# A new front end in one block: token lists by matmul and gathers for an MoE and attention layer

## The chip, the cores and the metric

The kernel runs on one core of one Trainium2 chip. TensorE (PE) multiplies, VectorE (DVE), ScalarE (ACT) and GpSimd (POOL) do the rest, and SyncE (SP) issues most transfers. The metric is the device time of one execution in microseconds; lower is better.

## The reference

A batch of 8 x 512 tokens of width 256 is normalised. The normalised rows go two ways, and both results are added to the input.

```python
xn = _layernorm(x)                                   # 4096 rows of 256
x = x + attention(xn, qkv_w, out_w, bias_p, bias_a, rope_freqs) + ffn(xn, Wg, w1, w2)

# ffn: 16 experts of width 1024, at most C = 256 tokens each
gate = softmax(xr @ Wg); idx = argmax(gate)
onehot = one_hot(idx, E)
loc = sum((cumsum(onehot) - 1) * onehot)             # place of a token in its expert's list
dispatched[idx, loc] = xr                            # where loc < C
h = relu(einsum('ecm,emf->ecf', dispatched, w1))
expert_out = einsum('ecf,efm->ecm', h, w2)
combined = expert_out[idx, min(loc, C - 1)] * (gate[idx] * (loc < C))

# attention: 16 heads of 64, rotary q and k, softmax of scores * SCALE + kb
kb = -max(bias_p, 0.01) * log1p(max(bias_a, 0.01) * dist)
```

## The kernel before

All products of weights and rows, and those of attention, are made of three fp16 matmuls: each fp32 operand is scaled by a power of two and split into a high half (the fp16 rounding) and a low half (what the rounding leaves), and hi·hi, hi·lo and lo·hi are added in PSUM. The program has three blocks, one behind the other; between two blocks all engines meet.

`prepare` loads x in eight batches (SP), normalises it (bn_stats, L350 on VectorE, a quarter of the tiles at L261 on GpSimd), turns each batch on TensorE (L478) and makes the router's logits in fp32 (L463). The turned batch is split and stored to `xt_dram` for attention. VectorE then builds one-hot rows (L409 to L414), TensorE adds them up along partitions (L488, L489), and VectorE turns that into each token's place by a running sum over the 32 tiles in five doubling steps (L417 to L437). GpSimd scatters each of 32 tiles of normalised fp32 rows to `slots_dram` with one indirect transfer (L118): 24 in this block, eight in the next. Meanwhile TensorE turns the attention weights (L502), ScalarE and VectorE split them. ScalarE makes 16 logarithm strips of 128x896 for the attention bias, and ScalarE and VectorE scale them.

`experts` runs over 16 experts, two buffers each. In expert e TensorE multiplies the rows with w1 (L786, 48 matmuls of 128x256), turns the next expert's rows (L766, four), and multiplies with w2 (L801, 48 matmuls). ScalarE takes squares of the weights of expert e+2 (L659), from which the scale comes, makes w2's high half of e+1 (L638), relu and the high half of hidden values (L645), the rows' high half (L651), and rows_out (L665), which copies the result and signals `o_sb`. VectorE makes w1's high half (L709), the four low halves of 128x1024 (L719), the hidden low halves (L728) and the rows' low half (L724). SP loads w1 of e+2 (L126) when w1's low half of e is made, the rows (L607), and w2 of e+2 (L129). GpSimd's queue stores the result (L624). All orders are written out by hand in each engine's program: an engine does its instructions in that order, and one that waits holds up what stands behind it. TensorE's rows_out of e also waits for `o_sb` of e-1.

`attention` runs over eight batches with four head groups each and takes nearly 1030 us. It reads the turned x (L961), the split weights, the strips and the experts' rows, which it gathers with GpSimd (L1023). The context parts are turned by a DMA (L957).

## Time and profile before

| | |
|---|---|
| runs | 1388.92, 1393.96, 1400.49 us |
| median | 1393.96 us |
| profiled execution | 1396.31 us, span 1394.6 us |
| mean granted clock of TensorE | 0.931 |
| PE, DVE, ACT, POOL busy | 89%, 81%, 74%, 50% |
| first expert matmul | 135.57 us |
| last expert matmul | 315.25 us |
| attention's first matmul | 321.63 us |

How the rows are read. A row of the view by stretches has the stretch, its length, the busy time of PE, PEld (weight loads of TensorE), DVE, ACT and POOL, each with the number of instructions, then the granted clock (1 is full speed), the busy share of the DMA engines and GB/s. A row of a group has line, engine, operation, output<-input, shapes and count, then busy us and mean ns of one, then the idle time ahead of it and what ended it. A row of the timeline has start, duration, engine, line and operation; SPq is SyncE's queue, and in brackets stands the idle time before the instruction. A row of one line or one tile has the count, the shortest, median and longest duration in ns, and the first and last start. Under it, for transfers, stands the time from issue to landing.

### The profile page before, as it was taken

How to read it: one execution, taken by the hardware profiler on the slowest of the kernel's cores; microseconds unless marked ns; L12 is line 12 of the kernel's file. 1: busy time of each engine (PE TensorE's matmuls, PEld its weight loads, DVE VectorE, ACT ScalarE, POOL GpSimd, SP SyncE). 2: the span in 40 equal slices, each digit the busy share in tenths (PEclk: the TensorE clock that was granted, in tenths of full speed). 3: DMA queues.
4: the chain of work that ended last, by engine and by line, in shares of the span. 5: the costliest groups of instructions: out<-in, count | busy, mean ns of one | idle time of the engine just before them, and what ended most of it. 6: DMA issues, size and time to landing. Idle time of an engine off the chain costs nothing.

```text
span 1394.6 us, 33951 instructions
## 1 busy us (share of the span) xinstructions
PE 1243.3 (89%) x13412; PEld 943.8 (68%) x13412; DVE 1128.8 (81%) x2198; ACT 1037.6 (74%) x1891; POOL 704.0 (50%) x536
## 2 busy tenths in 40 slices
PE   5631999996799999999999999999999999999985
PEld 5621888892477777767677777766777776767654
DVE  6865999982388888888888888878888888888875
ACT  3765888861488888878778788878887887878763
POOL 3053000001676657657666666667676666657500
PEclk7565999996699999999999999999999999999997
DMA  8526677730544334534544533454356335335521
GB/s 273 211 73 227 212 237 242 237 107 8 151 103 126 92 92 145 125 94 120 166 105 101 145 100 92 112 140 115 109 137 147 95 92 145 100 93 126 134 60 46
DMA packets 172685, 182.47 MB, mean 131 GB/s; under 512 B 78066, under 2 KB 150783, under 8 KB 172528
## 3 DMA queue, kind: packets, MB, share of 16 engines
q1 hardware_dynamic: 160256, 160.03, 41.0%
q0 software_dynamic: 4352, 12.41, 2.3%
q10 hardware_dynamic: 7920, 7.87, 2.0%
q8 instruction: 106, 1.74, 0.5%
q14 instruction: 51, 0.42, 0.1%
HBM read 109.12 MB, written 54.56 MB: 117 GB/s over the span
## 4 chain that ended last, share of the span: by engine, by line
PE 60%; DMA 6%; DVE 5%; ACT 3%; issue 3%; SPq 0%; DVEq 0%; ACTq 0%
PE ps_t L1296 14%; PE ps_x L1252 12%; PE ps_o L1312 10%; PE ps_s L1285 7%; PE ps_x L1272 7%; PE ps_s L1286 6%; DMA ot<-ctx_parts 5%; PE ps_x L1262 4%; ACT pt_hi L1065 2%; DVE ctx_parts L1168 2%; DVE yacc L1176 1%; DVE neg L1190 1%; DMA kswap<-qk_dram 1%; ACT prob L1089 0%; DVE ctxt L1158 0%
## 5 line engine op out<-in xcount | busy, mean ns | idle before, releaser
L1147 DVE SCALAR_TENSOR_TENSOR pt_lo<-ps_t,pt_hi 128x1024 f16<-128x1024 f32 x256 | 312.9, 1222 | 143.6 <-ACT pt_hi L1065 143.3
L1089 ACT ACTIVATE prob<-neg,neg_max 128x512 f32<-128x512 f32 x512 | 362.9, 713 | 9.9 <-DVE neg_max L1190 9.9
L1190 DVE CUSTOM_DVE_ANT_0 neg<-ps_s,strips,score_scale 128x512 f32<-128x512 f32 x512 | 361.8, 744 | 5.2 <-PE ps_s L1286 5.1
L1065 ACT ACTIVATE pt_hi<-ps_t 128x1024 f16<-128x1024 f32 x256 | 262.3, 1024 | 114.1 <-PE ps_t L1296 114.1
L1296 PE MATMUL ps_t<-ident,prob 128*128 128x128 f32 x2048 | 271.1, 274 | 4.6 <-ACT prob L1089 4.2
L1008 POOL TENSOR_TENSOR parts<-rot,parts 128x1024 f16<-128x1024 f32 x62 | 132.3, 2135 | 270.1 <-ACT parts L1060 270.1
L1296 PEld LDWEIGHTS ps_t<-ident,prob 128*128 128x128 f32 x2048 | 236.4, 142 | 39.8 <-issue 11.2
L1312 PE MATMUL ps_o<-val_hi,pt_hi 128*128 128x64 f16 x2048 | 206.8, 193 | 15.2 <-DVE ctxt L1158 13.5
L1312 PE MATMUL ps_o<-val_lo,pt_hi 128*128 128x64 f16 x2048 | 206.8, 193 | 0.0
L1312 PE MATMUL ps_o<-val_hi,pt_lo 128*128 128x64 f16 x2048 | 206.8, 193 | 0.0
L1285 PE MATMUL ps_s<-qk 128*128 128x512 f16 x512 | 196.0, 383 | 6.9 <-DVE neg_max L1190 2.9
L1312 PEld LDWEIGHTS ps_o<-val_hi,pt_hi 128*128 128x128 f16 x2048 | 184.7, 98 | 17.9 <-DVE ctxt L1158 16.1
L1286 PE MATMUL ps_s<-kswap,qk 128*128 128x512 f16 x512 | 195.4, 382 | 0.0
L1312 PEld LDWEIGHTS ps_o<-val_lo,pt_hi 128*128 128x128 f16 x2048 | 182.1, 98 | 2.9
L1312 PEld LDWEIGHTS ps_o<-val_hi,pt_lo 128*128 128x128 f16 x2048 | 182.2, 98 | 0.0
L1252 PE MATMUL ps_x<-xcur,wqkv_hi 128*128 128x512 f16 x512 | 162.3, 400 | 10.9 <-PEq L533 6.1
L1272 PE MATMUL ps_x<-wout_hi,ot 128*128 128x256 f16 x512 | 99.1, 281 | 23.5 <-DMA ot<-ctx_parts 22.6
L996 POOL TENSOR_TENSOR rot<-proj,cos 128x512 f32<-128x512 f32 x62 | 79.0, 1274 | 74.6 <-ACT proj L1051 43.9
L1051 ACT COPY proj<-ps_x 128x512 f32<-128x512 f32 x124 | 72.8, 587 | 47.2 <-PE ps_x L1252 47.2
L1252 PEld LDWEIGHTS ps_x<-xcur,wqkv_hi 128*128 128x128 f16 x512 | 51.1, 101 | 80.3 <-issue 14.0
L1262 PE MATMUL ps_x<-wqkv_hi,xcur 128*128 128x256 f16 x512 | 99.4, 282 | 4.9 <-DVE val_lo L1133 4.2
L1252 PE MATMUL ps_x<-xcur,wqkv_lo 128*128 128x512 f16 x256 | 102.5, 400 | 0.0
(184 smaller groups left out, 2553.5 us busy)
## 6 DMA issues: line engine op xcount, KB each, us to landing
raw<-in_L_ffn_w_dram SPq DMA_DIRECT2D x32, 1024.0 KB, 7.1
qk_dram<-parts SPq DMA_DIRECT2D x128, 256.0 KB
qk<-qk_dram SPq DMA_DIRECT2D x32, 1024.0 KB, 5.3
kswap<-qk_dram SPq DMA_DIRECT2D x64, 256.0 KB, 6.5
xa<-in_L_attn_x_dram SPq DMA_DIRECT2D x8, 512.0 KB, 6.4
xt_dram<-xth SPq DMA_DIRECT2D x8, 512.0 KB, 5.1
slots_dram<-zeros SPq DMA_DIRECT2D x4, 1024.0 KB, 8.3
xa<-slots_dram SPq DMA_DIRECT2D x16, 256.0 KB, 5.3
```

The source lines that it names most:

```text
L1008: nc.gpsimd.tensor_tensor(parts[:, w, 1], rot[:, w], parts[:, w, 0], ALU.subtract).then_inc(parts_lo, 1)
L1065: nc.scalar.activation(pt[0][:, (l - 1) % 2].rearrange("p q k c -> p q (k c)"), ps_t[l % 2][:], ACT.Copy, scale=P_SCALE).then_inc(turned_h ...
L1089: nc.scalar.activation(prob[:, l % 2, q, :], neg[:, l % 2, q, :], ACT.Exp, bias=neg_max[:, 2 * (l % 2) + q:2 * (l % 2) + q + 1], scale=-1. ...
L1147: nc.vector.scalar_tensor_tensor(out=pt[1][:, (l - 1) % 2].rearrange("p q k c -> p q (k c)"), in0=ps_t[l % 2][:], scalar=P_SCALE, in1=pt[0 ...
L1190: nc.vector.tensor_tensor_reduce(neg[:, l % 2, q, :], ps_s[q][:], strips[:, h, start:start + S], score_scale[:, 0:1], 3.0e38, ALU.add, ALU ...
L1252: last = nc.tensor.matmul(ps_x[:], wt[a][:, kt, c:c + P], xcur[:, x, kt, :], start=(m == 0), stop=(m == 3 * KT - 1))
L1262: last = nc.tensor.matmul(ps_x[:, i * M:(i + 1) * M], xcur[:, x, kt, t:t + P], wt[a][:, kt, c:c + HG * D], start=(m == 0), stop=(m == 3 * ...
L1272: last = nc.tensor.matmul(ps_x[:, i * M:(i + 1) * M], ot[:, x, kt, t:t + P], wot[a][:, 2 * g + kt, :], start=(m == 0), stop=(m == 5))
L1285: nc.tensor.matmul(ps_s[q][:], qk[:, j % 2, 0, k // 2, t:t + P], qk[:, j % 2, 1, k // 2, :], start=True, stop=False)
L1286: nc.tensor.matmul(ps_s[q][:], qk[:, j % 2, 0, k // 2, t:t + P], kswap[:, j % 2, k // 2, :], start=False, stop=True).then_inc(scored, 1)
L1296: last = nc.tensor.transpose(ps_t[l % 2][:, q, kt * P:(kt + 1) * P], prob[:, (l - 1) % 2, q, kt * P:(kt + 1) * P], ident[:])
L1312: last = nc.tensor.matmul(ps_o[:, c:c + D], pt[x][:, l % 2, q, kt, :], val[a][:, l2 // 8 % 4, kt, hd:hd + D], start=(m == 0), stop=(m == 3 ...
```

## The change

`prepare` and `experts` become one block, `front`. What it does:

- The rows are kept as fp16 halves side by side in `xhl_dram` (4096 rows of 512). ScalarE makes the high half from xa, GpSimd the low half (`low`). There is no turned copy in memory; attention loads its x with a DMA that turns it.
- Places come from TensorE: the one-hot rows by `before`, plus the tiles' totals by `earlier`, summed in one PSUM bank. Then for each tile VectorE compares a row of 256 numbers with the token's place (`lists`), and two matmuls of that with the one-hot rows, weighted by row number and tile number (`named`), give for each slot of each expert the number of the token that is in it (`chosen`).
- GpSimd gathers the rows of an expert by these numbers, two indirect transfers per expert, and SP turns them with two DMAs.
- GpSimd also does the angles, the cosines, the split of the attention weights in eight pieces of 128x1024 (`split_piece`), and the scaling of the 16 strips (`weigh`). SP turns each piece with a DMA (`turn_piece`). The weights' layout changes with it; the number of matmuls in attention is the same.
- ScalarE makes one logarithm strip per expert, and the scales of the attention weights come in expert 0 (`weight_scales` on VectorE).
- The experts' result is stored on SP's queue instead of GpSimd's.

```diff
-def scatter(nc, slots_dram, scatter_to, xa, t):
-
-    return nc.gpsimd.indirect_dma_start(
-        slots_dram[:, :], bass.IndirectOffsetOnAxis(ap=scatter_to[:, t:t + 1], axis=0), xa[:, t, :], None,
-        bounds_check=E * C - 1, oob_is_err=False)
...
+            def turn(e):
+                r = e % 2
+                sp.wait_ge(ld_rows[r], 32 * (e // 2 + 1))
+                wait(sp, h_ps, 4 * e - 4)
+                for t in range(CT):
+                    sp.dma_start_transpose(dt[:, r, :, :, t * P:(t + 1) * P].rearrange("p a k c -> p (a k) c"),
+                                           rows[:, r, t, :]).then_inc(d_turned[r], 16)
...
+            turn(0)
+            for e in range(E):
+                r = e % 2
+                if e + 2 < E:
+                    sp.wait_ge(w1_lo, 2 * e + 2)
+                    load_expert(sp, raw, 0, w1, w2, e + 2, r, ld_we[r][0])
+                    sp.wait_ge(w2_lo, 2 * e + 2)
+                    load_expert(sp, raw, 1, w1, w2, e + 2, r, ld_we[r][1])
+                if e + 1 < E:
+                    turn(e + 1)
...
+                if 2 <= e < 2 + PIECES // 2:
+                    turn_piece(2 * e - 4)
+                    turn_piece(2 * e - 3)
+                sp.wait_ge(o_sb, e + 1)
+                sp.dma_start(eo_v[e], eo[:, r]).then_inc(o_stored[r], 16)
...
+            def low(b):
+                pool.wait_ge(x_hi, b + 1)
+                pl.tensor_tensor(xhl[:, b % RING, :, 1, :], xa[:, b * TPB:(b + 1) * TPB, :], xhl[:, b % RING, :, 0, :],
+                                 ALU.subtract).then_inc(x_lo, 1)
+
+            def gather(e):
+                r = e % 2
+                if e == 0:
+                    pool.wait_ge(chosen_ready, CT)
+                    for b in range(NB - RING, NB):
+                        pool.wait_ge(xhl_stored[b % RING], stored(b))
+                wait(pool, d_turned[r], 32 * (e // 2))
+                for t in range(CT):
+                    pl.indirect_dma_start(rows[:, r, t, :], None, xhl_dram[:, :],
+                                          bass.IndirectOffsetOnAxis(ap=chosen[:, t, e:e + 1], axis=0),
+                                          bounds_check=TOK - 1, oob_is_err=False).then_inc(ld_rows[r], 16)
...
+                pl.tensor_scalar(src, src, scale[:, which:which + 1], None, ALU.mult).then_inc(piece_hi, 1)
+                pool.wait_ge(piece_hi, 2 * i + 1)
+                pl.tensor_copy(hi, src).then_inc(piece_hi, 1)
+                pool.wait_ge(piece_hi, 2 * i + 2)
+                pl.tensor_tensor(lo, src, hi, ALU.subtract).then_inc(piece_lo, 1)
+
+            def weigh(i):
+                h = LN_ORDER[i]
+                pool.wait_ge(ln_ready, i + 1)
+                pl.tensor_scalar(strips[:, h, :], strips[:, h, :], coef[:, h:h + 1], None, ALU.mult).then_inc(strips_ready, 1)
...
+            gather(0)
+            gather(1)
+            angles()
+            pool.wait_ge(scale_ready, 1)
+            pool.wait_ge(coef_ready, 1)
+            done = 0
+            for e in range(E):
+                if e + 2 < E:
+                    gather(e + 2)
+                if 1 <= e < 1 + PIECES // 2:
+                    split_piece(2 * e - 2)
+                    split_piece(2 * e - 1)
+                if e == 4:
+                    cosines()
+                if e >= 5:
+                    while done <= e - 1:
+                        weigh(done)
+                        done += 1
...
+                for t in range(NT):
+                    if t >= LISTS:
+                        dve.wait_ge(list_used, t - LISTS + 1)
+                    nc.vector.tensor_scalar(lists[:, t % LISTS, :], iota_c[:], col[:, 4, t:t + 1], None, ALU.is_equal).then_inc(list_ready, 1)
+                dve.wait_ge(list_used, NT)
...
+            for t in range(NT):
+                pe.wait_ge(list_ready, t + 1)
+                for i in range(CT):
+                    last = nc.tensor.matmul(psi[i], lists[:, t % LISTS, i * P:(i + 1) * P], named[:, t].rearrange("p v e -> p (v e)"),
+                                            start=(t == 0), stop=(t == NT - 1))
+                last.then_inc(list_used, 1)
...
-                sp.dma_start(xcur[:].rearrange("p h k s -> p (h k s)"), xt_dram[b]).then_inc(x_loaded, 16)
+                sp.dma_start_transpose(xcur[:].rearrange("p h k s -> p (h k) s"), xhl_dram[b * S:(b + 1) * S, :]).then_inc(x_loaded, 16)
```

How the instructions move, at three places. First SyncE in the expert loop. Before, one expert (of many alike) reads: w1 load, rows, w2 load.

```order
L126 DMA raw<-in_L_ffn_w_dram 128x2x1024 [waits w1_lo]
L607 DMA xa<-slots_dram 128x2x256 [waits d_ps]
L129 DMA raw<-in_L_ffn_w_dram 128x8x256 [waits w2_lo]
L126 DMA raw<-in_L_ffn_w_dram 128x2x1024 [waits w1_lo]
L607 DMA xa<-slots_dram 128x2x256 [waits d_ps]
```

Now, on the same engine, from expert 2 on. L107 and L110 are the w1 and w2 loads, L258 the turns of the next expert's rows, L267 the turns of two weight pieces (in experts 2 to 5 only), L305 the store of the result:

```order
L107 DMA raw<-in_L_ffn_w_dram 128x2x1024 [waits w1_lo]
L110 DMA raw<-in_L_ffn_w_dram 128x8x256 [waits w2_lo]
L258 DMA_TRANSPOSE xa<-xa 128x4x128 [waits h_ps,ld_rows1]
L258 DMA_TRANSPOSE xa<-xa 128x4x128
L267 DMA_TRANSPOSE wqkv<-xcur 128x16x128 [waits piece_lo]
L267 DMA_TRANSPOSE wqkv<-xa 128x16x128 [waits piece_lo]
L305 DMA expert_dram<-xa 128x2x256 [waits o_sb]
L107 DMA raw<-in_L_ffn_w_dram 128x2x1024 [waits w1_lo]
```

The store, which waits for the result of expert e, now stands ahead of both loads of the next turn of the loop; before it was on GpSimd's queue. Second, GpSimd. Before, its part of the same stretch is the last scatters and 16 stores:

```order
L617 MEMSET ones_e 128x128
L118 DMA slots_dram<-xa,scatter_to 4096x256 x8
L624 DMA expert_dram<-xa 128x2x256 [waits o_sb] x16
L533 UNCONDITIONAL_BRANCH [waits o_stored1,o_stored0]
L987 UNCONDITIONAL_BRANCH [waits barrier_Pool_Activation_PE_DVE_SP_gather]
```

Now one turn of its loop with two weight pieces (L337 are gathers, L368 the scaling, L370 the high half, L372 the low half of a piece):

```order
L337 DMA xa<-xhl_dram,chosen 128x512 [waits d_turned0]
L337 DMA xa<-xhl_dram,chosen 128x512
L368 TENSOR_SCALAR strips<-strips,scale 128x1024 [waits piece_turned0]
L370 CAST xcur<-strips 128x4x256 [waits piece_hi]
L372 TENSOR_TENSOR xcur<-strips,xcur 128x4x256 [waits piece_hi]
L368 TENSOR_SCALAR strips<-strips,scale 128x1024 [waits piece_turned1]
L370 CAST xa<-strips 128x4x256 [waits piece_hi]
L372 TENSOR_TENSOR xa<-strips,xa 128x4x256 [waits piece_hi]
L337 DMA xa<-xhl_dram,chosen 128x512 [waits d_turned1]
```

The next gathers stand behind six elementwise operations. Third, VectorE between the places and expert 0 after the change: the list operations (L643), the indices (L646, L647), and the low halves of expert 0's weights (L610):

```order
L639 TENSOR_REDUCE col<-xa 128x32 [waits chain_a]
L643 TENSOR_SCALAR wlo<-iota_c,col 128x256 [waits chain_a]
L643 TENSOR_SCALAR wlo<-iota_c,col 128x256 x15
L643 TENSOR_SCALAR wlo<-iota_c,col 128x256 [waits list_used] x16
L646 COPY col<-psx 128x32 [waits list_used]
L647 SCALAR_TENSOR_TENSOR chosen<-col 128x16 [waits chain_a]
L646 COPY col<-psx 128x32
L647 SCALAR_TENSOR_TENSOR chosen<-col 128x16 [waits chain_a]
L610 SCALAR_TENSOR_TENSOR wlo<-raw,scale_e,whi 128x1024 [waits w1_hi]
```

The second half of the list operations waits until TensorE has used a buffer of the ring of 16, and the low halves stand behind them.

## Rows read from the trace of the kernel before

**Rows 1.** The trace by stretch: span, then busy time of PE, PEld, DVE, ACT, POOL

```profile
...
56.84:78.50 21.66, 5.80 (x29) 5.01 (x28) 18.84 (x52) 18.93 (x21) 0.00 (x0) 0.58 0.01 4
...
110.00:135.57 25.57, 2.26 (x8) 1.74 (x9) 14.29 (x27) 16.31 (x18) 9.35 (x10) 0.50 0.70 241
135.57:315.50 179.93, 179.61 (x1624) 159.13 (x1624) 165.13 (x303) 138.34 (x180) 10.82 (x15) 0.99 0.61 207
...
```

**Rows 2.** Timeline of VectorE, 66 to 80 us: start, duration, operation

```profile
...
66.69 0.43 DVE L414 CAST onehot<-rt 128x512 f16<-128x512 f32 x1
...
78.28 0.19 DVE L437 TENSOR_TENSOR gate<-col 128x32 f32<-128x32 f32 x1
...
```

**Rows 3.** Groups of instructions of GpSimd, 78 to 135 us

```profile
...
L118 POOL DMA_INDIRECT slots_dram<-xa,scatter_to x32 | 32.7, 1023 | 44.9 <-DVE gate L437 35.2 <-issue 9.7
...
```

**Rows 4.** Timeline, where the experts start

```profile
...
135.57 0.59 PE L786 MATMUL psh<-xa,whi 128*128 128x256 f16 x2 [1.49 <-DVE xa L724]
...
```

**Rows 5.** Groups of instructions in the expert loop, 135 to 316 us

```profile
...
L801 PE MATMUL pso<-whi,xa 128*128 128x256 f16 x512 | 87.4, 273 | 0.0
...
L719 DVE SCALAR_TENSOR_TENSOR wlo<-raw,scale_e,whi 128x1024 f16<-128x1024 f32 x60 | 74.2, 1278 | 0.0
...
L659 ACT ACTIVATE junk_e<-raw 128x2048 f32<-128x2048 f32 x28 | 53.8, 1921 | 1.9 <-DMA raw<-in_L_ffn_w_dram 0.7
...
L709 DVE TENSOR_SCALAR whi<-raw,scale_e 128x2048 f16<-128x2048 f32 x15 | 19.3, 1286 | 0.5
...
L724 DVE TENSOR_TENSOR xa<-psd,xa 128x512 f16<-128x512 f32 x16 | 10.9, 682 | 4.4 <-ACT xa L651 4.4
...
```

**Rows 6.** Timeline of TensorE, SyncE and ScalarE, 266 to 281 us

```profile
...
266.80 0.27 PE L801 MATMUL pso<-whi,xa 128*128 128x256 f16 x1
266.91 0.27 PE L801 MATMUL pso<-wlo,xa 128*128 128x256 f16 x1
...
269.86 0.37 SPq L126 DMA_DIRECT2D raw<-in_L_ffn_w_dram  x1
...
271.91 0.69 ACT L665 ACTIVATE xa<-pso,un_e 128x512 f32<-128x512 f32 x1 [0.60 <-PE pso L801]
272.25 0.37 SPq L129 DMA_DIRECT2D raw<-in_L_ffn_w_dram  x1
...
280.91 0.37 SPq L126 DMA_DIRECT2D raw<-in_L_ffn_w_dram  x1
...
```

**Rows 7.** Groups of instructions of TensorE, 21.9 to 57 us

```profile
...
L463 PE MATMUL psg<-wg_sb,xt 128*128 128x16 f32 x112 | 24.0, 367 | 0.0
...
```

**Rows 8.** Tile got, the gathers of attention

```profile
...
DMA to landing us min/median/max: 4.1/4.5/6.7
```

**Rows 9.** Line L957, the turns by DMA in attention

```profile
...
L957 SPq DMA_TRANSPOSE ot<-ctx_parts x32: 1332/2062/5309, 414.2 to 1380.5; - x32
...
DMA to landing us min/median/max: 3.6/4.1/8.6
```

**Rows 10.** Tile rot, GpSimd's operations in attention: min, median, max ns

```profile
...
L996 POOL TENSOR_TENSOR rot<-proj,cos x62: 1256/1272/1290, 344.5 to 1294.2; 128x512 f32<-128x512 f32 x62
...
L1008 POOL TENSOR_TENSOR parts<-rot,parts x62: 2122/2136/2145, 365.8 to 1314.7; 128x1024 f16<-128x1024 f32 x62
...
```

**Rows 11.** Line L261, GpSimd's share of the normalisation

```profile
...
L261 POOL TENSOR_SCALAR xa<-xa,moments,sd x8: 1284/1344/1404, 12.3 to 42.9; 128x256 f32<-128x256 f32 x8
...
```

**Rows 12.** Line L1168, a VectorE operation of attention with two inputs

```profile
...
L1168 DVE SCALAR_TENSOR_TENSOR ctx_parts<-ctxt,ctx_parts x64: 680/683/1722, 398.5 to 1379.7; 128x512 f16<-128x512 f32 x64
...
```

**Rows 13.** Line L129, the loads of w2

```profile
...
DMA to landing us min/median/max: 7.0/7.9/8.3
```

**Rows 14.** Timeline, from the last expert matmul to attention's first

```profile
...
315.25 0.27 PE L801 MATMUL pso<-whi,xa 128*128 128x256 f16 x1
...
321.63 0.59 PE L1252 MATMUL ps_x<-xcur,wqkv_hi 128*128 128x512 f16 x1 [6.11 <-PEq L533]
```

**Rows 15.** DMA issues by group: count, KB each, median us to landing

```profile
...
xcur<-xt_dram SPq DMA_DIRECT2D x8, 512.0 KB, 4.3
...
```

More of the change, by code:

```diff
@@ L275, in deviations, with squares @@
                 nc.scalar.activation(sd[:, 0, tiles], moments[:, tiles, 1], ACT.Sqrt, bias=eps[:, 0:1]).then_inc(sd_ready, 1)
+            def squares(e):
+                r = e % 2
+                wait(act, n2_ready, e - 1)
+                for w in range(2):
+                    act.wait_ge(ld_we[r][w], 16 * (e // 2) + 16)
+                    if e == 0 and w == 0:
+                        act.wait_ge(numbers_ready, 4)
+                    wait(act, sq_done, 2 * e + w)
+                    if e == 1 and w == 0:
+                        act.wait_ge(sq_w, 4)
+                    nc.scalar.activation(junk[:], raw[:, r, w, :], ACT.Square, accum_out=wsq[:, r, w:w + 1]).then_inc(sq_done, 1)
@@ L769, in norms, with logits_of @@
-            def norms(n, r):
-                e = 2 * n + r
+            def logits_of(b):
+                pe.wait_ge(xt_32, b + 1)
+                for t in range(TPB):
+                    n = b * TPB + t
+                    for k in range(KT):
+                        last = nc.tensor.matmul(psl[:, n * E:(n + 1) * E], xt32[:, b % 2, k, t * P:(t + 1) * P],
+                                                wg_sb[:, k, :], start=(k == 0), stop=(k == KT - 1))
+                last.then_inc(logits_ready, 1)
@@ new lines, in _ @@
+            logits_of(NB - 1)
+            pe.wait_ge(onehot_ready, 1)
+            pe.wait_ge(masks_ready, 5)
+            for q in range(4):
+                nc.tensor.matmul(psn[:, 8 + q:9 + q], onehot[:, q * P:(q + 1) * P], onesh[:, 0:1], start=True, stop=True).then_inc(totals_ps, 1)
+            nc.tensor.matmul(psc, before[:], onehot, start=True, stop=False)
+            pe.wait_ge(totals_ready, 1)
+            for q in range(4):
+                last = nc.tensor.matmul(psc, totals[:, q, :], earlier[:, q, :], start=False, stop=(q == 3))
@@ new lines, in _ @@
+            last.then_inc(places_ready, 1)
+            pe.wait_ge(named_ready, 2)
+            for t in range(NT):
[4 more added lines that the diff above has]
+                last.then_inc(list_used, 1)
+            norms(1)
+            for e in range(E):
+                hidden(e)
+                if e == 0:
+                    pe.wait_ge(sq_w, 4)
+                    pe.wait_ge(scaling, 2 * SCALING)
+                    nc.tensor.matmul(psn[:, 4:8], ones[:], wsq_w[:], start=True, stop=True).then_inc(n2_w_ready, 1)
+                rows_out(e)
+                if e + 2 < E:
+                    if e == 0:
+                        pe.wait_ge(scale_ready, 1)
+                    norms(e + 2)
```

887 lines of the change are left out of this document (397 added, 490 removed).

## The prediction

> **What bounds it now.** I read the clock and span first, then the engines by stretch [rows 1]. Until 135.57 us TensorE waits: it is busy 5.80 of 21.66 us while VectorE works out the places, and 2.26 of 25.57 us before the experts. Then it runs 179.61 of 179.93 us at clock 0.99. The place chain stands in [rows 2]: one-hot at 66.69, last place operation at 78.28. Behind it GpSimd scatters 32 tiles one at a time, 32.7 us busy and 9.7 us of issue gaps [rows 3], and the rows come back through a load and a turn before the first expert matmul at 135.57 [rows 4]. In the loop I read the groups [rows 5]: (315.50 − 135.57)/16 = 11.25 us an expert. TensorE starts a matmul every 0.11 us (266.80, 266.91 in [rows 6]), so 96 of them take 10.5. VectorE is busy 165.13/16 = 10.3 us an expert and nearly back to back, ScalarE 8.6. Both are within 1 to 3 us of the pacer, so what is added to the loop is not free. Attention's matmuls, vector and scalar work are unchanged.
>
> **The sum**, against the profiled execution (1396.31 us, span 1394.6, 2.35 above the 1393.96 median).
>
> 1. *Start of the experts, 135.57 to 87: −48.6.* Logits take 24.0 us for 112 matmuls [rows 7] and end about 56, as now. One-hot needs five 128x512 operations of about 0.7 behind them: 60. The two name products, the totals and the five count matmuls: 63.5. Multiply and reduce: 65. The 32 list operations of 128x256 lie between the 0.19 of a 128x32 and the 0.43 of a 128x512 [rows 2]. I take 0.3 with the gap, since 256 columns stand midway: 9.6 us, to 75. Copies and indices 1: 76. Two gathers, the first 1.02 of issue and 0.3 of gap as L118 [rows 3], the second landing in 4.5 like attention's [rows 8]: 82 to 83. Two row turns, 1.33 to 2.06 each on the queue, landing 4.1 after issue [rows 9]: 87. With lists at 0.19 or 0.43 and turns at 1.3 or 5.3 the start lies between 83 and 99.
>
> 2. *Floor of an expert: −8.6.* Row transposes leave TensorE, L724 (0.68) leaves VectorE, the cast of rows leaves ScalarE [rows 5]. 10.5 for 96 matmuls and 0.2 for the norms give 10.7 against 11.25, sixteen times. Bounds: 0, where VectorE still paces (the pitch of 11.05 in [rows 6] less 0.68 is 10.4, which says no), and −9.
>
> 3. *Expert 0: +6.5.* VectorE gets 18 small operations for the projection scales, 0.2 each: 3.7. The angles on GpSimd run beside it: 3 for shared-port waits. Bounds 0 and +10.
>
> 4. *Four experts with two weight pieces each: +20.* A piece is three GpSimd operations of 128x1024. Their price is unseen for one input. The nearest rows of its width are L1008, 2.12 to 2.15 with two inputs [rows 10], of its kind L261, 1.28 for 256 columns [rows 11]. I take 2.13 for each of the three, as the width matches: 12.8 us an expert. VectorE's L719 (four times 1.28) reads two tensors in SBUF, and L709 one. L1168, which also reads two, takes 680 ns alone and up to 1722 [rows 12], so it can wait 1.04 us for one GpSimd operation. I let 3.5 of the five wait a whole 2.13, in the 0.7 of the time that GpSimd is busy: 5.2, and +5 on 10.7 an expert, 15.7 in all. Zero is one end. The other is five whole waits, 10.7 an expert, +42. The Trainium skill (SBUF — State Buffer, section "Who interferes with whom") states that such an overlap blocks the later instruction fully, not partly. The trace agrees for two-input operations; by that rule taken strictly the end of +42 is the value. I stay below it since L1168's median of 683 beside a half-busy GpSimd shows most overlaps missed.
> On the one-input price the skill speaks for the change: GPSIMD Engine Reference, section "Engine selection", calls one-input operations roughly line-rate there. By it the sum would be about 10 lower; L261's row says otherwise, at 5 ns a column for two arithmetic steps.
>
> 5. *Expert 5: +3.5.* GpSimd does cosines (L996: 1.27) and five strips of 896 columns in a row, some 1.9 each by L1008: 11 us of exposure at the rate above (5.2 for 12.8), less the slack. Bounds 0 and +10.
>
> 6. *Order on the sync queue: +15.* The expert's store moves from GpSimd's queue to SP's, ahead of both next weight loads. Now the w1 load goes at 269.86, the w2 load at 272.25, while the rows_out of the expert before ends at 272.6 [rows 6]. After the change both are issued behind the store, which waits for rows_out. Then a cycle closes: store and two issues 1.5, w2 landing 7.9 [rows 13], one Square 1.92 and its read-out 0.2, rows_out 0.7: 12.2 us from one rows_out to the next. It is above 10.7. On queue behind the waiting store are also both row turns of the next expert. 1.5 an expert for the last ten: +15. For experts 1 to 4 the 15.7 hide it. Bounds: 0, if w2 lands sooner than 6.4, and +30, if two loads issued together need 9.4. The Ln on ScalarE (0.9 an expert) fits while the loads land.
>
> 7. *End: +2.* Today 6.1 us pass between the last expert matmul and attention's first [rows 14]. The last store, last logarithm, last strip and the turned x come behind it now: 0 to 4. Attention's x loads turned by DMA cost nothing: the old load lands 4.3 us after issue [rows 15], a turn 4.1. Turning qkv and out weights on TensorE disappears inside step 1.
>
> Sum: −48.6 − 8.6 + 6.5 + 20 + 3.5 + 15 + 2 = −10.2. 1396.3 − 10.2 − 2.35 gives **1384 us**. Its own range, 1370 to 1400.
>
> **Rivals.**
>
> *Side work hidden.* GpSimd's port waits fall into VectorE's slack and the w2 loads land in time. What is left is −48.6 − 8.6 + 3.7 + 2: 1343 us (1340 to 1369). For it: VectorE has 0.3 us an expert of slack, ScalarE 2.6, and L1168's median. Against it: L719 lies back to back. The first nine experts show it.
>
> *GpSimd paces the loop (ends slower).* The gather for expert e+2 stands on GpSimd's queue behind the split pieces of the experts before, so when a piece takes longer the rows come late and TensorE waits. L261's rate, 1.28 for 256 columns [rows 11], makes a 128x1024 one-input operation 5.1. A piece is then 12.3 and an iteration with two gathers 27. From the scales ready at 101, 14 us into expert 0 (5.3 of hidden matmuls, then VectorE's work): 4 × 27, then 26 for cosines and five strips, 8 for gather and turn, and eight experts of 12: 339 against 315.5 now. With the end +2 that is +25.5: 1420 us. Each further microsecond per operation is worth 20. It decides from 3.3 us an operation, and is slower than before from 3.8. Against it: L261 does two arithmetic steps, the split one.
>
> *Port lock in full.* Step 4 at +42: 1406 us (1400 to 1412). For it the maximum of L1168; against it the median.
>
> *The start gains less or the loads take longer.* Lists at 0.43, turns at 5.3 as when a load is ahead of them [rows 9], or w2 landing 1.2 later in all ten: +12, 1396 us (1385 to 1408). In this form the change does not bring the start it describes. The scatter rows speak against a start later than 99, since 42 us of them go whatever else happens.
>
> **Chances.** Forecast 0.40, side work hidden 0.22, GpSimd paces 0.13, lock in full 0.12, late start or loads 0.13. About 1%, 13.9 us, is what a measurement tells from no change: faster is below 1380, slower above 1408. Faster: 0.22, four tenths of the forecast case 0.17, 0.02 of the late one: 0.41. Slower: 0.13 and 0.05 of the lock: 0.18. Same: 0.41. The range leaves out the lower part of the hidden case (0.07) and the GpSimd case (0.13): 1346 to 1410.
>
> **What would show it.** Step 1: the first expert matmul between 83 and 99 us, 32 list operations of 0.2 to 0.43. Steps 2 and 6: the pitch of experts 6 to 13, 12.2 if the cycle closes and 10.7 if not; in the first case ScalarE waits for raw's landing before its second Square, and rows_out ends later than 1 us after the next expert's first matmul. Step 4: L610's duration in experts 1 to 4, 1.28 alone and up to 3.4 with a whole wait, and the duration of L368 and L370 on GpSimd, 2.1 or 5. If the hidden matmuls wait for the row turn and that for the gather, GpSimd paces. Step 7: the gap between the last expert matmul and attention's first. The forecast is wrong above all if a one-input operation of 1024 columns on GpSimd is far from 2.1 us, or w2's landing far from 7.9 behind a store.

## The result and the profile after

| | before | changed |
|---|---|---|
| median of 26 runs | 1389.98 us (1376.6 to 1400.49) | 1403.97 us (1388.25 to 1421.79) |
| ratio | | 1.009, 95% interval 1.0061 to 1.0119 |
| profiled execution, span | 1396.31, 1394.6 us | 1404.30, 1402.6 us |

The change makes the kernel about 0.9% slower. The ratio is of the fast runs alone; over all runs the quotient of the medians is 1.010. The forecast was 1384, a small gain. 1404 lies outside the 1370 to 1400 of the sum, on the side of a loss; it is inside the 1346 to 1410 of the whole forecast. The medians differ by 14.0 us, the spans of the two profiled executions by 8.0 only, and the table shares out these 8. "Pitch" is the time from one expert's first hidden matmul to the next one's (from the timeline of TensorE).

| stretch | before | changed | difference |
|---|---|---|---|
| to the first expert matmul | 135.6 | 82.6 | -53.0 |
| expert 0 | 13.2 | 18.8 | +5.6 |
| experts 1 to 4, mean pitch | 11.1 | 15.9 | +18.9 in all |
| expert 5 | 11.2 | 20.0 | +8.8 |
| experts 6 to 14, mean pitch | 11.2 | 13.5 | +21.2 in all |
| last expert matmul | 315.3 | 316.9 | |
| from there to attention's first | 6.4 | 7.7 | +1.3 |
| attention | 1073.0 | 1078.0 | +5.0 |

53 us are won ahead of the experts and 54.6 are lost in them. Attention takes 1073.0 us before, not the "nearly 1030" of the description above. First, the trace of the changed kernel by stretch, columns as in [rows 1]:

```profile
56.84:82.63 25.79, 9.49 (x76) 5.44 (x77) 22.68 (x66) 16.54 (x17) 9.22 (x9) 1.00 0.45 134
82.63:101.40 18.77, 13.17 (x101) 10.88 (x101) 14.20 (x23) 12.09 (x14) 17.78 (x12) 0.97 0.65 205
101.40:164.80 63.40, 51.43 (x394) 41.64 (x395) 59.19 (x79) 41.07 (x50) 57.19 (x27) 0.85 0.86 201
164.80:184.80 20.00, 13.62 (x101) 10.63 (x101) 19.66 (x20) 9.64 (x12) 19.11 (x11) 0.83 0.96 224
184.80:317.10 132.30, 110.30 (x979) 93.55 (x977) 115.64 (x176) 87.38 (x110) 64.45 (x33) 1.00 0.69 183
```

Up to expert 5 GpSimd (fifth pair) is nearly always busy and so is VectorE (third); TensorE has gaps, and its granted clock there is 0.85, where before it was 0.99 over the whole loop. Its largest wait in the loop is for VectorE's low halves of the hidden values (us in all, times, longest):

```profile
PE pso L743 <- DVE xa L616: 34.1, 23, 6.1
```

Second, VectorE's groups in the loop of the changed kernel, which answer to [rows 5]:

```profile
L610 DVE SCALAR_TENSOR_TENSOR wlo<-raw,scale_e,whi 128x1024 f16<-128x1024 f32 x60 | 85.0, 1457 | 0.0
L616 DVE SCALAR_TENSOR_TENSOR xa<-psx,xa 128x512 f16<-128x512 f32 x64 | 41.5, 681 | 9.5 <-ACT xa L482 9.4
L600 DVE TENSOR_SCALAR whi<-raw,scale_e 128x2048 f16<-128x2048 f32 x15 | 26.7, 1782 | 0.5
L62 DVE TENSOR_SCALAR scale_e<-expo 128x2 int32<-128x2 int32 x14 | 8.7, 618 | 0.5
L64 DVE TENSOR_SCALAR inverse_e<-expo 128x2 int32<-128x2 int32 x14 | 8.4, 602 | 0.5
L59 DVE TENSOR_SCALAR expo<-expo 128x2 int32<-128x2 int32 x14 | 7.7, 548 | 0.5
...
```

The work is the same as before, only longer. L616, which reads PSUM and one block of SBUF, is as long as ever. The large ones grew by 10.8 us (60 x 0.18) and 7.4 us (15 x 0.5). The surprise is the small ones: a 128x2 operation takes 0.17 us alone and 0.22 to 0.62 in the mean here, a few long ones (up to 1.98) among many short. Over the chain of ten that makes the scales of one expert, this is 2.2 us an expert, 31 us in the loop. Third, GpSimd, with its shortest, median and longest durations in ns. The strips' line:

```profile
L377 POOL TENSOR_SCALAR strips<-strips,coef x16: 2517/2545/4623, 187.5 to 318.9; 128x896 f32<-128x896 f32 x16
```

The scaling of a weight piece:

```profile
L368 POOL TENSOR_SCALAR strips<-strips,scale x8: 2842/3102/4341, 110.1 to 173.1; 128x1024 f32<-128x1024 f32 x8
```

The cast that makes its high half:

```profile
L370 POOL CAST xa<-strips x4: 1036/1047/1904, 120.4 to 176.5; 128x1024 f16<-128x1024 f32 x4
```

A multiplication by a column takes 2.8 ns an element of a row, so 2.84 us for 1024, more than the two-input operation of that width (2.12 us, [rows 10]). The cast takes half of the two-input one. Fourth, a piece of the timeline of the changed kernel in experts 9 and 10 (SPq is SyncE's queue):

```profile
226.53 0.37 SPq L305 DMA_DIRECT2D expert_dram<-xa  x1
226.95 0.47 SPq L107 DMA_DIRECT2D raw<-in_L_ffn_w_dram  x1
227.46 0.54 SPq L110 DMA_DIRECT2D raw<-in_L_ffn_w_dram  x1
228.10 6.70 SPq L258 DMA_TRANSPOSE xa<-xa  x2
...
```

ScalarE in the same stretch:

```profile
238.04 1.91 ACT L456 ACTIVATE junk<-raw 128x2048 f32<-128x2048 f32 x1 [1.26 <-DMA raw<-in_L_ffn_w_dram]
...
239.95 0.67 ACT L488 ACTIVATE xa<-pso,un 128x512 f32<-128x512 f32 x1
```

VectorE behind it:

```profile
241.73 1.57 DVE L62 TENSOR_SCALAR scale_e<-expo 128x2 int32<-128x2 int32 x1
243.33 1.49 DVE L63 TENSOR_SCALAR expo<-expo 128x2 int32<-128x2 int32 x1
```

And GpSimd:

```profile
242.24 2.55 POOL L377 TENSOR_SCALAR strips<-strips,coef 128x896 f32<-128x896 f32 x1
```

Two mechanisms can be read in it. The w2 load goes out at 227.46, behind the store of the expert before. It has landed by 238.04, ScalarE takes its Square, and only then makes rows_out (239.95), whose end lets the next store and the next loads go: 14.1 us from one rows_out (225.82) to the next. Then the next scale chain meets a strip multiplication on GpSimd, and two of its operations take 1.57 and 1.49 instead of 0.17.

### The profile page after: what moved, and what is told of

It reads as the page before. It is cut to its first block, busy times and chain, and to the rows that moved or that the text cites. A ratio compares the mean times of both kernels' runs of the same rounds, so it can differ in the third digit from the quotient of the medians.

```text
span 1402.6 us, 33781 instructions
## 1 busy us (share of the span) xinstructions
PE 1249.9 (89%) x13355; PEld 939.0 (67%) x13355; DVE 1141.8 (81%) x2128; ACT 1013.0 (72%) x1831; POOL 849.0 (61%) x594
## 4 chain that ended last, share of the span: by engine, by line
PE 60%; DVE 5%; DMA 5%; ACT 3%; issue 3%; SPq 0%; DVEq 0%; ACTq 0%
PE ps_t L1270 14%; PE ps_x L1226 12%; PE ps_o L1286 10%; PE ps_s L1259 6%; PE ps_x L1246 6%; PE ps_s L1260 6%; DMA ot<-ctx_parts 4%; PE ps_x L1236 4%; ACT pt_hi L1039 2%; DVE ctx_parts L1142 2%; DVE yacc L1150 2%; DVE neg L1164 1%; ACT prob L1063 0%; DMA kswap<-qk_dram 0%; DVE ctxt L1132 0%
## 5 line engine op out<-in xcount | busy, mean ns | idle before, releaser
L1286 PE MATMUL ps_o<-val_hi,pt_hi 128*128 128x64 f16 x2048 | 208.8, 194 | 17.3 <-DVE ctxt L1132 15.4
L1226 PE MATMUL ps_x<-xcur,wqkv 128*128 128x512 f16 x768 | 198.5, 397 | 12.2 <-PEq L127 7.4
L1286 PEld LDWEIGHTS ps_o<-val_hi,pt_hi 128*128 128x128 f16 x2048 | 185.8, 99 | 20.0 <-DVE ctxt L1132 18.2
L1226 PEld LDWEIGHTS ps_x<-xcur,wqkv 128*128 128x128 f16 x768 | 76.7, 101 | 114.3 <-issue 19.6
L743 PE MATMUL pso<-whi,xa 128*128 128x256 f16 x512 | 96.4, 287 | 34.1 <-DVE xa L616 34.1
L1246 PE MATMUL ps_x<-wout,ot 128*128 128x256 f16 x768 | 100.4, 283 | 24.4 <-DMA ot<-ctx_parts 23.4
L1246 PEld LDWEIGHTS ps_x<-wout,ot 128*128 128x128 f16 x768 | 74.4, 101 | 55.2 <-DMA ot<-ctx_parts 28.0
## 6 DMA issues: line engine op xcount, KB each, us to landing
xa<-in_L_attn_x_dram SPq DMA_DIRECT2D x8, 512.0 KB, 10.7
```

Source lines behind the costliest of these rows:

```text
L743: last = nc.tensor.matmul(pso[r][:, t, :], hid[:, r, a, f, t * P:(t + 1) * P], split[b][:, r, 1, f * M:(f + 1) * M], start=(m == 0), stop= ...
L1226: last = nc.tensor.matmul(ps_x[:], wt[:, c, a, kt, :], xcur[:, x, kt, :], start=(m == 0), stop=(m == 3 * KT - 1))
L1246: last = nc.tensor.matmul(ps_x[:, i * M:(i + 1) * M], ot[:, x, kt, t:t + P], wot[:, :, a, 2 * g + kt, :], start=(m == 0), stop=(m == 5))
L1286: last = nc.tensor.matmul(ps_o[:, c:c + D], pt[x][:, l % 2, q, kt, :], val[a][:, l2 // 8 % 4, kt, hd:hd + D], start=(m == 0), stop=(m == 3 ...
```

## The experiments

Theory A: GpSimd's side work holds the VectorE operations that run beside it. Theory B: SyncE's new order closes a cycle through ScalarE. Theory C: gathers stand behind side work on GpSimd's queue. The runs follow, with pitches in us from one profiled execution each; medians are of 4 to 10 runs (26 for the changed kernel), and ratios are to the kernel before on the same chip:

| run | exp. 0 | 1 to 4 | 5 | 6 to 14 | last matmul | median | ratio (95%) |
|---|---|---|---|---|---|---|---|
| changed | 18.8 | 15.9 | 20.0 | 13.5 | 316.9 | 1404.0 | 1.009 (1.0061-1.0119) |
| e1 no side work | 15.3 | 14.2 | 14.1 | 13.6 | 301.0 | 1380.9 | 0.9923 (0.9882-0.9964) |
| e2 order | 19.3 | 16.1 | 19.3 | 12.4 | 307.9 | 1386.4 | 1.0008 (0.997-1.0047) |
| e3 pieces, strips moved | 17.5 | 16.0 | 19.0 | 13.6 | 315.1 | 1399.2 | 1.0073 (1.0034-1.0112) |
| e4 e2 and e3 | 17.5 | 15.5 | 13.3 | 11.4 | 287.7 | 1370.3 | 0.9882 (0.9812-0.9951) |
| e5 e1 and e2 | 15.6 | 14.1 | 15.5 | 11.4 | 281.9 | 1362.0 | 0.9818 (0.9743-0.9893) |
| e6 before, store on SP | 13.0 | 12.8 | 13.9 | 12.6 | 337.0 | 1406.6 | 1.0144 (1.0077-1.021) |
| e7 before, 16 strips on GpSimd | 12.7 | 13.6 | 13.6 | 13.6 | 348.9 | 1425.2 | 1.0282 (1.0222-1.0342) |
| e8 one piece an expert, early scales | 12.7 | 15.4 | 12.5 | 11.7 | 284.7 | 1360.3 | 0.9816 (0.9758-0.9873) |
| e9 e7 at another time | 13.0 | 11.2 | 11.1 | 11.2 | 316.6 | 1391.8 | 1.0042 (1.0011-1.0072) |
| e10 plain x loads | 17.5 | 16.9 | 15.5 | 13.8 | 317.1 | 1398.9 | 1.0116 (1.0068-1.0164) |
| e11 e8 with the angles off GpSimd | 11.9 | 13.3 | 12.5 | 11.9 | 277.1 | 1358.6 | 0.9815 (0.9777-0.9854) |
| e12 e11 with timed strips on GpSimd | 12.3 | 12.9 | 12.0 | 11.4 | 272.3 | 1356.0 | 0.9776 (0.9725-0.9827) |

**e1, no side work on GpSimd.**

```diff
-            angles()
...
-                    split_piece(2 * e - 2)
-                    split_piece(2 * e - 1)
...
-                        weigh(done)
```

> The changed kernel with GpSimd's side work left out: no angles, no split pieces (a constant block is turned in their place, so SyncE's queue keeps its eight piece turns), no cosines, no scaling of strips. GpSimd keeps the front end and the 32 gathers. Theory A (VectorE waits for the port that it shares with GpSimd, even with its 128x2 operations): the 31 us by which nine small scale operations are longer in the loop, and the 18 us of L610 and L600, go; the pitch of experts 1 to 5 falls from 13.4 to 20 to 12 to 13, the whole loop from 234 to about 200 us, time about 1365 to 1372. Theory B (the order on SyncE's queue, store ahead of both loads, sets the pitch): the loop stays above 13.5 an expert in experts 6 to 13 and the time falls only by what experts 0 to 5 lose, 1385. Theory C (gathers queued behind the pieces): as A for experts 1 to 5, but VectorE's small operations in experts 6 to 13 stay long.

Expert 0 fell by 3.5 us, experts 1 to 4 by 1.7 each and expert 5 by 5.9, 16 in all. Experts 6 to 14 did not move: 13.6. The run takes away what theory C needs as well, so the 16 us are not shared out between A and C. For experts 6 to 14 theory A alone is refuted. The delay of the small operations there cost nothing by itself, since something else paced these experts. TensorE's largest wait is now for ScalarE's squares, which wait for the loads:

```profile
PE psn L706 <- ACT junk L446: 27.3, 12, 4.0
```

**e2, order alone.**

```diff
+                if e:
+                    sp.wait_ge(o_sb, e)
+                    sp.dma_start(eo_v[e - 1], eo[:, 1 - r]).then_inc(o_stored[1 - r], 16)
                 if e + 1 < E:
                     turn(e + 1)
...
-                sp.wait_ge(o_sb, e + 1)
-                sp.dma_start(eo_v[e], eo[:, r]).then_inc(o_stored[r], 16)
```

> The changed kernel with only SyncE's order changed: in each expert both weight loads go out before the store of the expert before. Theory A: GpSimd's work still holds VectorE, so the loop falls only by the part in which ScalarE waits for raw: pitch of experts 6 to 13 from 13.6 to about 13.0, time 1398. Theory B: the cycle of store, loads, landing, Square and rows_out opens, pitch of experts 6 to 13 near 11, time 1375 to 1380.

Experts 9 to 13 came to 11.4, steady; experts 1 to 5 stayed. B holds for the late experts, with the same strip multiplications in them. ScalarE waits for raw nowhere in experts 9 to 14 (its waits there are for TensorE and for the scales). Expert 7 took 17.9 us, and there the trace shows theory C: five strips in a row, the gather for expert 8 behind them, and on SyncE's queue the next row turn and behind it the next w1 load:

```profile
188.25 15.61 POOL L380 TENSOR_SCALAR strips<-strips,coef 128x896 f32<-128x896 f32 x5
204.01 1.87 POOL L340 DMA_INDIRECT xa<-xhl_dram,chosen  x1 [0.16 <-issue]
210.03 2.50 SPq L258 DMA_TRANSPOSE xa<-xa  x2
212.58 0.58 SPq L107 DMA_DIRECT2D raw<-in_L_ffn_w_dram  x1
```

**e3 and e4, pieces and strips to ScalarE and VectorE,** without and with the order of e2.

```diff
-                pl.tensor_scalar(src, src, scale[:, which:which + 1], None, ALU.mult).then_inc(piece_hi, 1)
-                pl.tensor_copy(hi, src).then_inc(piece_hi, 1)
-                pl.tensor_tensor(lo, src, hi, ALU.subtract).then_inc(piece_lo, 1)
+                nc.scalar.activation(hi, src, ACT.Copy, scale=scale[:, which:which + 1]).then_inc(piece_hi, 1)
...
+                nc.vector.scalar_tensor_tensor(out=lo, in0=src, scalar=scale[:, which:which + 1], in1=hi,
+                                               op0=ALU.mult, op1=ALU.subtract).then_inc(piece_lo, 1)
...
-                pl.tensor_scalar(strips[:, h, :], strips[:, h, :], coef[:, h:h + 1], None, ALU.mult).then_inc(strips_ready, 1)
+                nc.scalar.activation(strips[:, h, :], strips[:, h, :], ACT.Copy, scale=coef[:, h:h + 1]).then_inc(strips_ready, 1)
```

> The changed kernel with the split pieces done by ScalarE (high half, 1.14 us each) and VectorE (low half, 1.28 each) in experts 1 to 4, and the strips scaled on ScalarE (1.0 each). GpSimd keeps gathers, angles and cosines. Theory A: VectorE gets 2.6 us an expert in experts 1 to 4 and loses the port waits: pitch there 13 to 14 instead of 17.5, small operations at 0.17 again from expert 1 on, time about 1375. Theory B: only experts 1 to 4 get faster, 6 to 13 stay at 13 to 14, time 1390. If ScalarE with 1.0 more an expert becomes the pacer, experts 6 to 13 stay at 13 too, but with short small operations.

> Both edits together: pieces and strips off GpSimd, and both weight loads ahead of the store. If the two causes add, pitch of experts 6 to 13 at 10.8 to 11.5, of 1 to 4 at 13 to 14, loop about 190 us, time 1355 to 1362. If either alone already gives the floor, it equals the better of the two single runs.

e3 came out at 1399.2, 24 us above what A said and 9 above what B said. Experts 6 to 14 stayed at B's 13.6, and experts 1 to 4 at 16.0. e4 has the same edit, and its timeline of ScalarE shows a wait that the edit made: a buffer for a piece is free only when SyncE has turned it, and ScalarE, VectorE behind it, now waits for that ahead of expert 2's rows_out:

```profile
127.77 1.15 ACT L487 ACTIVATE xcur<-strips,scale 128x1024 f16<-128x1024 f32 x1 [1.52 <-DMA wqkv<-xcur]
132.14 1.15 ACT L487 ACTIVATE xa<-strips,scale 128x1024 f16<-128x1024 f32 x1 [3.23 <-DMA wqkv<-xa]
```

In e4 experts 6 to 14 stand at 11.4; expert 3, in which this wait falls, takes 20.9, and the time missed the expected 1355 to 1362 by 8 us. The first experts of e3 and e4 are no test of A, since the new wait takes what was won.

**e5, e1 with e2's order.**

> The leave-out of the first run (no angles, pieces, cosines, strip scaling on GpSimd; a constant block is turned in place of the pieces) together with both weight loads ahead of the store. Theory order-and-port: with both gone, experts 6 to 13 stand at TensorE's floor of 10.7 to 10.8, experts 1 to 5 at 11.5 to 13 since row and piece turns still load SyncE's queue; last expert matmul near 265 to 272, time 1350. Rival: if the row turns by DMA hold the rows back, experts 6 to 13 stay above 11.2 with TensorE waiting for the turned rows.

Experts 7 to 12 run at 10.7 to 11.1: floor reached. Against e2's 11.4 the strips on GpSimd cost about 0.5 an expert there, not the 2.5 of their length. Experts 1 to 6 miss the expectation at 12.3 to 15.7, with no side work at all, and the time missed its 1350 by 12 us. SyncE's timeline points to the cause, one turn of its loop in expert 4:

```profile
139.91 0.95 SPq L107 DMA_DIRECT2D raw<-in_L_ffn_w_dram  x1
140.91 0.49 SPq L110 DMA_DIRECT2D raw<-in_L_ffn_w_dram  x1
141.45 2.12 SPq L297 DMA_DIRECT2D expert_dram<-xa  x1
143.66 4.56 SPq L258 DMA_TRANSPOSE xa<-xa  x2
148.26 6.39 SPq L267 DMA_TRANSPOSE wqkv<-xcur  x2
154.70 1.06 SPq L107 DMA_DIRECT2D raw<-in_L_ffn_w_dram  x1
```

Two row turns take 4.6 us and two piece turns 6.4 on the queue, all back to back, so the next w1 load goes out 14.8 us after this one. In this turn the queue itself is the pacer. That is read from the trace alone: no run leaves the turns out, and expert 6 (15.3), which has no piece turns, is not explained.

**e6, the kernel before with only the store moved.**

```diff
+                if e >= 3:
+                    sp.wait_ge(o_sb, e - 2)
+                    sp.dma_start(eo_v[e - 3], eo[:, 1 - r]).then_inc(o_stored[1 - r], 16)
...
-            over_experts(store)
```

> The kernel before with one edit: the expert's store goes from GpSimd's queue to SyncE's, ahead of the next w1 load, row load and w2 load. Theory B (the cycle store, loads, landing, Square, rows_out): the pitch goes from 11.1 to 12.2 to 14 in every expert, +15 to +35 us, time 1405 to 1425. Rival (the order costs only together with the row turns by DMA or with a slowed VectorE): pitch stays below 11.4, time within 5 us of before.

Experts 1 to 13 take 12.3 to 13.9 us each, and the kernel is 1.44% slower: the order is harmful without any of the rest. ScalarE's wait for raw in the loop went from 0.7 us to (us in all, times, longest):

```profile
ACT junk_e L664 <- DMA raw<-in_L_ffn_w_dram: 22.0, 16, 2.9
```

**e7 and e9, the kernel before with 16 strip multiplications on GpSimd,** right after the store, and in e9 held back by one wait (the first two added lines are e9's alone).

```diff
                 pool.dma_start(eo_v[e], eo[:, r]).then_inc(o_stored[r], 16)
+                if e + 3 <= E:
+                    pool.wait_ge(w1_hi, e + 3)
+                nc.gpsimd.tensor_scalar(strips[:, e, :], strips[:, e, :], onesf[:, 0:1], None, ALU.mult).then_inc(extra, 1)
```

> The kernel before with one addition: after each expert's store GpSimd multiplies one strip of 128x896 by one (the form of L377, one input and a scalar column). Theory A (a one-input GpSimd operation holds VectorE's 128x2 and two-input operations for its whole length of 2.5 us): VectorE is nearly back to back there, so the pitch grows by 1 to 2.5 us, +15 to +35 us, time 1405 to 1425, and some small or L719 operations show 1.5 to 3.8 us. Rival (only GpSimd operations with two inputs collide): nothing longer on VectorE, time as before.

> The kernel before with the same 16 GpSimd multiplications of one 128x896 strip as in the seventh run, but each starts when VectorE has finished w1's high half of the next expert but one, so that it lies beside the low halves of the hidden values (which read PSUM and one block of SBUF) and not beside the 128x2 operations. Theory (where the operation lands decides: it holds VectorE only when VectorE asks for the port meanwhile): pitch 11.1 to 12.0 instead of 13.65, time at most 12 us above before. Rival (a GpSimd operation costs VectorE its whole length wherever it stands): pitch again near 13.6, +40 us.

e7 lost 2.82%, and its pitch grew by 2.5 us, the whole 2.54 of the GpSimd operation. VectorE's timeline in e7:

```profile
230.60 0.17 DVE L60 TENSOR_SCALAR expo_e<-expo_e 128x2 int32<-128x2 int32 x1
230.80 1.52 DVE L61 TENSOR_SCALAR expo_e<-expo_e 128x2 int32<-128x2 int32 x1
232.36 1.48 DVE L62 TENSOR_SCALAR expo_e<-expo_e 128x2 int32<-128x2 int32 x1
233.88 0.17 DVE L63 TENSOR_SCALAR scale_e<-expo_e 128x2 int32<-128x2 int32 x1
```

GpSimd in the same stretch of e7:

```profile
231.28 2.54 POOL L626 TENSOR_SCALAR strips<-strips,ones_e 128x896 f32<-128x896 f32 x1
```

GpSimd's operation lasts from 231.28 to 233.82. The first small one (L61) is let go at 232.32, inside it; the second (L62) is held until it has ended. 14 of the 16 operations do this. None of the 64 low halves of e7 is longer (its L722: 1272 to 1298 ns), but none of them lay beside such an operation. And e9, VectorE's timeline with the same 16 operations, 3.1 us behind the start of the store instead of 0.8:

```profile
232.15 1.28 DVE L733 SCALAR_TENSOR_TENSOR xa<-psh,xa 128x512 f16<-128x512 f32 x2
233.34 1.27 DVE L724 SCALAR_TENSOR_TENSOR wlo<-raw,scale_e,whi 128x1024 f16<-128x1024 f32 x1
234.54 1.28 DVE L733 SCALAR_TENSOR_TENSOR xa<-psh,xa 128x512 f16<-128x512 f32 x2
```

GpSimd in e9:

```profile
232.33 2.52 POOL L628 TENSOR_SCALAR strips<-strips,ones_e 128x896 f32<-128x896 f32 x1 [2.40 <-DVE whi L714]
```

Nothing is longer, though 14 of its low halves (L724) lie beside such an operation. The pitch is 11.1 as before, and the time 0.4% above before against 2.8%. The operation's place among VectorE's, not its length, sets its price.

**e8, all that the runs so far suggest:** e2's order; one piece an expert in experts 1 to 8 (ScalarE and VectorE); strips on VectorE; attention's scales ahead of expert 0.

```diff
-                if 2 <= e < 2 + PIECES // 2:
-                    turn_piece(2 * e - 4)
-                    turn_piece(2 * e - 3)
+                if 2 <= e < 2 + PIECES:
+                    turn_piece(e - 2)
...
             routes()
+            weight_scales()
```

> The changed kernel with: both weight loads ahead of the store; one weight piece per expert in experts 1 to 8, high half on ScalarE, low half on VectorE; strips scaled on VectorE (0.68 each) ; the scales of the attention weights made before expert 0 instead of in it. GpSimd keeps gathers, angles, cosines. Expected: expert 0 at 13 to 15, experts 1 to 8 at 12.0 to 12.8 (VectorE 10.4 + 1.28 + 0.68), experts 9 to 14 at 11.1 to 11.3; last expert matmul at 276 to 284, time 1360 to 1366. Rival: the start moves late by the scale chain (85 to 88) and the gain at expert 0 is eaten, time 1370 as the kernel with both edits.

The time is 1360.3, inside its 1360 to 1366, but expert 1 took 19.1 us. GpSimd's timeline, the end of the angles and the gather for expert 2 behind them:

```profile
102.97 1.65 POOL L360 TENSOR_SCALAR strips<-strips 128x512 f32<-128x512 f32 x1
104.79 1.11 POOL L346 DMA_INDIRECT xa<-xhl_dram,chosen  x1 [0.17 <-issue]
```

The angles run from 79.02 to 104.6. So theory C holds for the angles, as it does for the five strips in e2. For the pieces it is open: in the changed kernel SyncE's row turns waited for gathers four times, 22.2 us in all, behind angles, pieces and strips, and no run separates the three.

**e10, plain x loads in attention.**

```diff
-                sp.dma_start_transpose(xcur[:].rearrange("p h k s -> p (h k) s"), xhl_dram[b * S:(b + 1) * S, :]).then_inc(x_loaded, 16)
+                sp.dma_start(xcur[:].rearrange("p h k s -> p (h k s)"), xhl_dram[b * S:(b + 1) * S, :].rearrange("(p t) n -> p (t n)", p=P)).then_inc(x_loaded, 16)
```

> The changed kernel with one edit in attention: the seven loads of x are plain loads of the same 512 KB, without the turn by DMA, so that attention computes on wrongly laid out rows. Theory D (the turning loads, 1.8 to 2.9 us on SyncE's queue instead of 0.58 and landing 0.5 later, delay the context turns and moves behind them): the stretch from the last expert matmul to the end falls from 1083 to 1090 us back to 1071 to 1079, time 1396. Rival: that stretch stays at 1083 or more and the time at 1404; then the longer attention is not from this load.

This is inconclusive. The profiled execution's stretch behind the experts was 1071.8 us (1085.7 in the changed kernel), but its six runs spread from 1390.7 to 1407.6 and the ratio is no better. Across all profiles this stretch is 1071.0 to 1079.4 in four profiles (before, e6, e7, e9) and 1073.1 to 1089.5 in nine with the new front end.

**e11, e8 with the angles and cosines on VectorE too,** angles in its idle time before the logits end.

```diff
-            angles()
...
+            for part in TWO_PI_PARTS:
+                link(nc.vector.scalar_tensor_tensor(out=sin[:], in0=cos[:], scalar=-part, in1=sin[:], op0=ALU.mult, op1=ALU.add))
```

> The kernel of the eighth run with the last side work also off GpSimd: angles on VectorE after the last normalisation (where it has 12 us of idle time before the logits end), cosines on VectorE in expert 5. GpSimd has only gathers in the loop. Expected: the gather for expert 2, which stood behind 24 us of angles, goes out at 80 to 84 instead of 104.8; expert 1 falls from 19.1 to 12.5 to 13.5, experts 2 and 3 from 14.3 and 15.0 to 12.5 to 13; last expert matmul at 271 to 276, time 1348 to 1354. Rival: experts 1 to 3 stay above 14 with ScalarE waiting for raw; then SyncE's row turns behind the loads set them, not the gather.

The gather for expert 2 goes out 22 us earlier than in e8, and expert 1 takes 12.6:

```profile
82.68 1.00 POOL L347 DMA_INDIRECT xa<-xhl_dram,chosen  x1 [3.86 <-DMA xa<-xa]
```

The last expert matmul came 7.6 us earlier than in e8, but the time is the same (ratios 0.9816 and 0.9815); in its profile the stretch behind the experts was 3.3 us longer, and the expected 1348 to 1354 was missed. Expert 3 at 15.0 was not explained.

**e12, e11 with the strips on GpSimd, timed as in e9.**

```diff
+                if e:
+                    pool.wait_ge(w1_hi, min(e + 2, E))
+                    weigh(e - 1)
```

> The kernel of the eleventh run, but the strips are scaled on GpSimd again (16 operations of 2.5 us), each one only after VectorE has finished w1's high half of the next expert, as in the ninth run. Theory (where it lands decides): VectorE is rid of 0.68 an expert and nothing is held up, pitch of experts 4 to 8 from 12.5 to 11.8 to 12.0, of 10 to 14 from 11.1 to 10.8, last expert matmul near 267 to 270, time 1348 to 1352. Rival (it costs whatever it costs wherever it stands, or it holds up the low halves with two inputs): pitch stays at 12.5 or rises, time 1358 or more.

Pitch 11.9 in experts 7 and 8 and 10.8 to 11.0 in 10 to 13, last matmul 4.8 us earlier than in e11. GpSimd is busy for 40.5 us with strips, the group of e12 from 82 to 275 us:

```profile
L354 POOL TENSOR_SCALAR strips<-strips,coef 128x896 f32<-128x896 f32 x16 | 40.5, 2530 | 60.2 <-DVE whi L577 43.4 <-ACT strips L471 16.7
```

VectorE's low halves, the group of e12:

```profile
L587 DVE SCALAR_TENSOR_TENSOR wlo<-raw,scale_e,whi 128x1024 f16<-128x1024 f32 x60 | 74.2, 1277 | 0.0
```

That is the duration of before, 1277 against 1278 in [rows 5].

The time is 1356.0 us, 2.2% below the kernel before: a version that beats both. It missed its 1348 to 1352, and against e11 (0.9815) the intervals of the ratios overlap, so that only the trace shows the gain of the timed strips.

## Why the prediction was wrong

Three terms of the sum failed by their size. Step 6, the order on SyncE's queue, took 12.2 us an expert for the late ones, and they took 13.5: about 10 us in all. Step 5 took 14.2 for expert 5, which took 20.0. Step 7 took attention at nothing, and it was 5.0 longer. Step 4 had the right number by luck.

- **Step 1 (start, -48.6): right, and somewhat low.** 82.6 against 87, just ahead of its 83 to 99. The 32 list operations took 0.28 each but started 0.2 apart (64.8 to 70.9), so that the indices were ready at 72 instead of 76.
- **Step 2 (floor 10.7): right,** shown in e5 (10.7 to 11.1) and in the late experts of e11 and e12. In the changed kernel nothing reached it.
- **Step 3 (expert 0, +6.5): 1.6 low.** Measured 18.8 against 17.2. e1, without angles, has 15.3, near the 3 us put on them; e11, without angles and with early scales, has 11.9.
- **Step 4 (experts 1 to 4, 15.7): the number right (15.9), the mechanism wrong.** I let L719 and L709 (now L610 and L600) wait whole operations, 5 us an expert. In experts 1 to 4 these are 9.6 us longer in all, and the 128x2 chain, which I had not thought of as held by GpSimd, 9.3. Over the whole loop the chain has 31 of some 49 us. But without any side work these experts still take 14.2 (e1), so the side work costs 1.7 each and not 5, and the other 3.5 above the floor are not the side work's. In e5's trace SyncE's queue is full of turns there. I had named the row turns as queued behind the waiting store, but put no time on them.
- **Step 5 (expert 5, 14.2): 5.8 low.** A strip costs GpSimd 2.55, not the 1.9 from L1008's row, and the two pieces of iteration 4 and the cosines reach into expert 5: GpSimd is busy 19.11 of its 20.00 us. e1, without them, has 14.1.
- **Step 6 (12.2 an expert): the mechanism right, the size low.** e6 shows it alone: 12.8. The terms: the w2 load was taken at its landing of 7.9 [rows 13]; two loads issued 0.5 us apart land in 9.3 (median). This, 1.4 more, makes 13.6, and 13.5 was measured; e1 has 13.6 with the chain's operations at 0.42 at most, so that their delays add nothing here. The step had named this end (+30 if the loads need 9.4) and not taken it. Ten experts times 1.0 was the largest single part of the error. The sign it gave, rows_out ending more than 1 us after the next expert's first matmul, did not come (0.2 to 0.8 us or earlier): TensorE waits for the same squares.
- **Step 7 (end, +2): right** for the gap, +1.3. That attention costs nothing did not hold: +5.0 in the profiles. e10 settles no cause, so this one stays open.
- Sum of the errors: -4.4 + 1.6 + 0.6 + 5.8 + 10 - 0.7 + 5.0 = 17.9; the span missed the forecast one (1384.4) by 18.2.
- **Side work hidden** is refuted: experts 0 to 8 took 11.7 to 20.0 us.
- **GpSimd paces (the slower rival): its place was wrong.** Multiplications by a column took 2.84 to 3.10 (shortest and median) for 1024 columns, under its point of decision of 3.3. Within the loop TensorE waited for no row turn. SyncE's queue did wait for gathers, 22.2 us in all, which the rival had not priced.
- **The start gains less or the loads take longer** (1385 to 1408) holds the measured time. Its half on the loads came true (9.3 instead of 7.9), its half on the start did not.
- **The port lock in full** (1406) comes near the measured time by luck: it needs 21.4 us for experts 1 to 4, and they took 15.9. e7 pays 2.5 for 2.5, e9 nothing. The Trainium skill (SBUF — State Buffer, "Who interferes with whom") states that the later instruction is fully blocked. That agrees with L1168 in the kernel before: of the 28 that start under GpSimd's two-input L997, all 21 that start more than 0.2 us before its end are held nearly to it, and take 0.87 to 1.72 instead of 0.68. In e7 it holds for L62 and not for L61, which is let go inside the GpSimd operation. The same section of the Trainium skill states this blocking also for VectorE operations with two SBUF inputs beside any GpSimd operation that reads SBUF. For the multiplication by a column that shows only in part: none of the 14 low halves beside one in e9 is longer than 1.28 us, while in the changed kernel 4 of the 13 beside one alone are (1.48 to 2.05).
- The one-input price of the Trainium skill (GPSIMD Engine Reference, "Engine selection": roughly line-rate) fits the cast at 1.04 us (VectorE's L610 takes 1.28 for as many columns) and not the multiplication at 2.84.
